# Masks added by VectorE instead of TensorE, and the first half's centring matmul before the stage barrier

**Profiler page.** One profiled execution on the slowest core, in us unless ns is written; L12 is line 12 of the kernel. 1 busy time (PEld: TensorE's weight loads), 2 busy tenths in 40 slices (PEclk: granted clock), 3 DMA queues, 4 the chain that ended last, 5 costly groups with the idle time before them and its releaser, 6 DMA issues.

```text
span 552.9 us, 11633 instructions; the slowest of 8 cores (546.4 to 552.9 us)
## 1 busy us (share of the span) xinstructions
PE 526.2 (95%) x4486; PEld 405.7 (73%) x4486; DVE 373.4 (68%) x701; ACT 343.7 (62%) x681; POOL 215.4 (39%) x234
## 2 busy tenths in 40 slices
PE   6989999999999988999999999999999899999897
PEld 5777877787755556788899888997755598566585
DVE  1596657656665556777787666674477689749985
ACT  1575766566556666677776666666376576339785
POOL 3254544445323654233333222224220329107933
PEclk8899999999999999999999999999999999999999
DMA  7941222222200000000000000020260000001200
GB/s 213 277 130 56 73 64 60 59 65 79 64 1 6 5 2 0 1 1 2 1 0 3 1 1 1 0 79 1 66 262 0 1 1 1 2 1 68 84 2 19
DMA packets 12430, 24.23 MB, mean 44 GB/s; under 512 B 4320, under 2 KB 5944, under 8 KB 11992
## 3 DMA queue, kind: packets, MB, share of 16 engines
q1 hardware_dynamic: 12376, 23.49, 13.8%
HBM read 22.95 MB, written 0.28 MB: 42 GB/s over the span
## 4 chain that ended last, share of the span: by engine, by line
PE 74%; DVE 11%; ACT 4%; issue 3%; PEldq 3%; POOL 1%; DMA 1%; PEld 1%; SPq 0%; POOLq 0%; DVEq 0%; ACTq 0%
PE ps L316 11%; PE ps L317 10%; PE ps L318 10%; PE ps L1015 6%; PE ps L714 5%; PE ps L691 5%; DVE moe_hl L312 4%; PE ps L726 3%; PE ps L702 3%; PEldq L441 3%; DMA wv<-in_wv 1%; POOL prob L2309 1%; PE ps L671 1%; PE ps L829 1%; PE ps L688 1%
## 5 line engine op out<-in xcount | busy, mean ns | idle before, releaser
L2373 POOL TENSOR_SCALAR prob<-prob,rsum 128x128 f32<-128x128 f32 (+3 forms) x64 | 47.9, 748 | 117.4 <-DVE rsum L1612 117.4
L312 DVE TENSOR_TENSOR pTl<-ps,pTh 128x512 fp32r<-128x512 f32 (+2 forms) x96 | 50.2, 551 | 46.2 <-ACT pTh L2123 45.9
L1953 ACT ACTIVATE uT<-ps,gshift,grstd 128x1024 f32<-128x1024 f32 (+1 forms) x32 | 36.8, 1151 | 43.5 <-PE ps L714 43.3
L2291 POOL TENSOR_TENSOR prob<-prob,sum 128x512 f32<-128x512 f32 x32 | 34.3, 1072 | 69.1 <-DVE sum L1453 62.8
L2123 ACT ACTIVATE pTh<-ps 128x512 fp32r<-128x512 f32 (+2 forms) x96 | 43.7, 490 | 24.7 <-PE ps L1015 24.2
L2114 ACT ACTIVATE prob<-ps,nmax 128x128 f32<-128x128 f32 (+3 forms) x64 | 47.6, 744 | 8.3 <-DVE nmax L1606 8.2
L312 DVE TENSOR_TENSOR moe_hl<-moe_h,moe_hh 128x512 fp32r<-128x512 f32 x48 | 47.8, 1021 | 7.3 <-ACT moe_hh L2195 5.5
L1435 DVE TENSOR_REDUCE max<-ps 128x8 f32<-128x512 f32 x32 | 22.0, 688 | 39.4 <-PE ps L691 39.4
L1606 DVE TENSOR_REDUCE nmax<-ps 128x1 f32<-128x128 f32 (+3 forms) x64 | 47.8, 748 | 0.2 <-PE ps L1005 0.2
L1015 PE MATMUL ps<-ident,prob 128*128 128x128 f32 x288 | 43.2, 277 | 0.9 <-POOL prob L2373 0.8
L1015 PEld LDWEIGHTS ps<-ident,prob 128*128 128x128 f32 x288 | 33.1, 140 | 10.2 <-POOL prob L2373 6.4
(11 more groups left out here) (355 smaller groups left out, 1382.5 us busy)
## 6 DMA issues: line engine op xcount, KB each, us to landing
xwin<-in_xwin SPq DMA_DIRECT2D x32, 256.0 KB, 2.7
moe_w<-in_moe_w SPq DMA_DIRECT2D x2, 2048.0 KB, 11.3
X<-in_x SPq DMA_DIRECT2D x4, 512.0 KB, 8.2
moe_cb<-rows SPq DMA_DIRECT2D x4, 512.0 KB, 5.3
wqkvT<-in_wqkv SPq DMA_DIRECT2D x1, 1536.0 KB, 11.9
moe_w<-in_moe_w SPq DMA_DIRECT2D x2, 512.0 KB
taps<-in_taps SPq DMA_DIRECT2D x1, 928.0 KB
wmaskf<-in_wmask SPq DMA_DIRECT2D x1, 512.0 KB
```

The costliest lines, as they stand in the source:

```text
L312: return eng.tensor_tensor(dst, whole, high.bitcast(F32), ALU.subtract)
L1953: act.activation(dst.rearrange("p h s q -> p s h q"), src.rearrange("p u (m h q) -> p (u m) h q", h=H0, q=QB), ACT.Identity, bias=gshift[: ...
L2373: pool.tensor_scalar(pr, pr, rsum2[:, s % 4:s % 4 + 1], 1.0, ALU.mult, ALU.mult).then_inc(nm_done, 1)
```

**Timings so far.**

| what | before |
|---|---|
| time, median of 3 (lowest to highest) | 549.87 us (549.38 to 550.67) |
| the profiled execution | 554.72 us, span of the slowest core 552.9 us |
| spans of the 8 cores | 546.4 to 552.9 us |
| granted TensorE clock of the cores | 0.994 to 1.0 |
| busy over the span, PE / DVE / ACT / POOL | 95% / 68% / 62% / 39% |
| chain that ended last: PE / DVE / ACT | 74% / 11% / 4% |
| DVE on one group of stage 1: max, subtract, sum, invert, add heads | 0.69, 0.69, 0.68, 0.20, 0.30 us |
| starts of the scores (L691) of successive groups, 60.8 to 150.3 us, on that chain | 3.57 to 5.48 us apart, 21 steps, mean 4.26 us |
| busy tenths of DVE in the 8 slices from 55 us to 166 us | 6, 5, 6, 6, 6, 5, 5, 5 |
| end of the expert stage on that chain: barrier, then centring | 435.33 to 437.46 us waiting at L441, 437.51 us L949 x4, 1.98 us |

**Reference program.**

```python
# L0: attention of each pixel over its 5x5 neighbourhood, 8 heads
scores = jnp.einsum('ngdhw,ngdhwk->nghwk', qh, kh)
scores = jnp.where(m_win[None, None], scores, -jnp.inf)
att = jax.nn.softmax(scores, axis=-1)
...
# L2: causal attention over 1024 tokens, 8 heads of 128
attn = jnp.einsum('bhqc,bhkc->bhqk', q, k) * SCALE
attn = jnp.where(causal_mask, -jnp.inf, attn)
attn = jax.nn.softmax(attn, axis=-1)
...
t = t + _L2_attn_ref(_ln_t(t), ...)   # _ln_t: (v - mean) / sqrt(var + eps)
t = t + _L2_ffn_ref(_ln_t(t), ...)    # top 2 of 8 experts
t = t + _L3_attn_ref(_ln_t(t), ...)
```

**Modification.**

- Stage 1: for groups 8 to 31 the mask matmul is dropped; VectorE adds the mask (f32) to the bank ahead of the maxima. Groups 0 to 7 stay.
- Stage 3, second half of the tokens: the mask matmul of each tile is dropped; VectorE adds the mask to the 128 diagonal columns ahead of the maximum.
- End of stage 3: what the second half's residual needs besides the last weighted sum is computed ahead of it, so that three VectorE instructions after the last matmul become one.
- Ends of stage 3 and of the first expert stage: TensorE does the first half's centring matmul ahead of the barrier, in place of idle matmuls (10 become 2, 6 become none), and the norm that follows does only the second half's after it.

```diff
-                    pe.matmul(ps[:, n % 2, :], identb[:], wmask[:, (i > 0) + (i == NB - 1), :], start=True, stop=False)
+                    on_pe = n < MASKS_ON_PE
+                    if on_pe:
+                        pe.matmul(ps[:, n % 2, :], identb[:], wmask[:, (i > 0) + (i == NB - 1), :], start=True, stop=False)
...
-                                           start=False, stop=(s == NB - 1))
+                                           start=not on_pe, stop=(s == NB - 1 or not on_pe))
...
+            def centre_first_half(added):
+
+                pe.wait_ge(xo_done, added)
+                pe.matmul(ps[:, 0, :], centre[:], XO[:, 0:HALF], start=True, stop=True).then_inc(mean_mm, 1)
...
-                    pe.matmul(ps[:, i, :], centre[:], src[:, x], start=True, stop=True).then_inc(mean_mm, 1)
+                    if one or i == 1:
+                        pe.matmul(ps[:, i, :], centre[:], src[:, x], start=True, stop=True).then_inc(mean_mm, 1)
...
-                        in_parts(pe, dst, qh[:, p, qs], ql[:, p, qs], xh[:, c:c + w], xl[:, c:c + w], stop=not last)
-                        if last:
+                        mm = in_parts(pe, dst, qh[:, p, qs], ql[:, p, qs], xh[:, c:c + w], xl[:, c:c + w], stop=not last or hf == 1)
+                        if last and hf == 0:
                             mm = pe.matmul(dst[:, w - P:w], identr[:], cmask[:], start=False, stop=True)
...
-                idle(10, 0)
+                pe.wait_ge(ex_done, TILES)
+                centre_first_half(1)
+                idle(2, 1)
                 end_stage(pe, k)
...
-                idle(6, 0)
+                pe.wait_ge(g_out, UNITS1)
+                centre_first_half(3)
                 end_stage(pe, k)
...
+                    if n >= MASKS_ON_PE:
+                        link(dve.tensor_tensor(ps[:, n % 2, :], ps[:, n % 2, :], wmaskf[:, (i > 0) + (i == NB - 1), :], ALU.add))
...
+                    if hf == 1:
+                        w = (t + 1) * P // 2
+                        own = ps[:, 2 * (s % 2) + 1, w - P:w]
+                        link(dve.tensor_tensor(own, own, cmask[:].bitcast(F32), ALU.add))
                     dve.tensor_reduce(nmax2[:, s % 8:s % 8 + 1], scored(s), AX.XY, ALU.max, negate=True).then_inc(mx_done, 1)
...
-                add_heads(1)
-                dve.wait_ge(xo_done, 2)
-
-                link(dve.tensor_scalar(dev[:, 0, :], XO[:, 0:HALF], side[:, 1:2], None, ALU.mult))
-                dve.scalar_tensor_tensor(XO[:, HALF:N], XO[:, HALF:N], side[:, 0:1], dev[:, 0, :], ALU.mult, ALU.add)
+                dve.wait_ge(xo_done, 1)
+                link(dve.tensor_scalar(dev[:, 1, :], XO[:, HALF:N], bproj[:], side[:, 0:1], ALU.add, ALU.mult))
+                link(dve.scalar_tensor_tensor(dev[:, 0, :], XO[:, 0:HALF], side[:, 1:2], dev[:, 1, :], ALU.mult, ALU.add))
+                dve.wait_ge(pv_mm, H2 * 2)
+                dve.scalar_tensor_tensor(XO[:, HALF:N], ps[:, 7, :], side[:, 0:1], dev[:, 0, :], ALU.mult, ALU.add)\
+                   .then_inc(xo_done, 1)
                 end_stage(dve, k)
```

More of the change, by code:

```diff
@@ L464, in build @@
         HIGH_AT = 16
+        MASKS_ON_PE = 8
         MASKS_AT = 11
@@ L1433, in below_max @@
                     wait(dve, pt_mm, n - 3)
+                    i = n % NB
+                    if n == MASKS_ON_PE:
+                        dve.wait_ge(d_const, 16 * (len(W_CONST) + 1))
+                        dve.wait_ge(d_mask, 16)
+                    if n >= MASKS_ON_PE:
+                        link(dve.tensor_tensor(ps[:, n % 2, :], ps[:, n % 2, :], wmaskf[:, (i > 0) + (i == NB - 1), :], ALU.add))
                     s = ps[:, n % 2, :].rearrange("p (j k) -> p j k", k=KB)
@@ L1587, in stage3 @@
                 wait_loaded(dve, 2)
+                dve.wait_ge(masks_ready, 1)
                 low_fold(2)
@@ L1605, in maxima @@
                     wait(dve, sc_mm, s + 1)
+                    hf, g, t = tile_of(s)
+                    if hf == 1:
+                        w = (t + 1) * P // 2
+                        own = ps[:, 2 * (s % 2) + 1, w - P:w]
+                        link(dve.tensor_tensor(own, own, cmask[:].bitcast(F32), ALU.add))
                     dve.tensor_reduce(nmax2[:, s % 8:s % 8 + 1], scored(s), AX.XY, ALU.max, negate=True).then_inc(mx_done, 1)
@@ L1620, in low_probT, with add_heads @@
                         low(dve, pTl[:, u % 2, keys, q], turn, pTh[:, u % 2, keys, q]).then_inc(t_low[bank], 1)
[L1622 to L1626, removed]
+                def add_heads():
+                    dve.wait_ge(pv_mm, H2)
+                    x = XO[:, 0:HALF]
+                    dve.scalar_tensor_tensor(x, ps[:, 6, :], bproj[:], x, ALU.add, ALU.add).then_inc(xo_done, 1)
                 made = len(FIRST_MADE)
@@ L1642, in stage3 @@
                     if s == 4 * H2 + PV_LAG:
-                        add_heads(0)
-                add_heads(1)
-                dve.wait_ge(xo_done, 2)
-                link(dve.tensor_scalar(dev[:, 0, :], XO[:, 0:HALF], side[:, 1:2], None, ALU.mult))
-                dve.scalar_tensor_tensor(XO[:, HALF:N], XO[:, HALF:N], side[:, 0:1], dev[:, 0, :], ALU.mult, ALU.add)
+                        add_heads()
+                dve.wait_ge(xo_done, 1)
[4 more added lines that the diff above has]
+                   .then_inc(xo_done, 1)
                 end_stage(dve, k)
@@ L1703, in add_experts @@
                     x = XO[:, m.cols[t]]
-                    dve.tensor_tensor(x, ps[:, 4 + t, :], x, ALU.add)
+                    dve.tensor_tensor(x, ps[:, 4 + t, :], x, ALU.add).then_inc(xo_done, 1)
                 weigh(0)
```

**Estimate beforehand.** The prediction took TensorE to bound both attention stages. Its terms, 5 (stage 1) + 3 (stage 3) + 3.4 (norms) = 11.4 us off 549.87 us, less 1 us for new waits, gave 539.5 us, range 535.5 to 545.

**Effect.** New time over old: 0.9834, so faster.

The kernel after takes 541.33 us (median of 4 runs, 540.59 to 542.15); beside it on the same chip the kernel before takes 550.27 us (549.38 to 551.99). The ratio is 0.9834, with a 95% interval of 0.9805 to 0.9863: 8.9 us less. The time is that of the slowest core, and one core can stand out: in the profiled execution of before it had a granted clock of 0.994 and a span 5 to 6.5 us longer than the rest. All of that lies ahead of group 8 (the ninth), whose scores start there at 51.94 us and at 45.2 to 46.6 us on the other cores; its granted clock was 0.88 over the first 28 us. Over the cores with a granted clock of 0.9985 or more, the median span went from 546.8 us to 538.6, 8.2 us less.

A forecast was written before the change was run, and what follows sets the result against it.

The forecast's parts named there:

- TensorE bounds both stages: Both attention stages: TensorE, busy 95% of the span, sets the pace; work leaving it shortens the kernel if VectorE keeps up.
- Stage 1, 7.2 us off TensorE: Stage 1: dropping the mask matmul frees about 0.30 of 0.31 us in each of 24 groups, 7.2 us.
- Stage 1, 2.2 us given back by VectorE: Stage 1: VectorE's added 0.69 us per group makes it level with TensorE in plainest steps; 5 of 7.2 us counted.
- Stage 3, 3 us: Stage 3: dropping the mask matmul saves 0.11 us in each of 32 tiles, 3.5 us, of which 3 counted.
- The norms, 2.0 and 1.4 us: First norm: second centring 1.0 us sooner, 2.0 in all; second norm: idle matmuls become one centring, one leaves path, 1.4.
- One more us for new waits: Whole kernel: 1 us taken back from the summed gain of 11.4 us for new waits.
- The strongest other way, VectorE as the pacer of stage 1 at 559 us: Stage 1: each of 24 groups takes VectorE's whole 0.69 us, 16 us lost against 6.4 won elsewhere; slower: chance 0.04.

**Why the prediction was right in its direction and range, and where it was off.**

**The outcome and its cause.** The change made the kernel 8.9 us faster by the medians (541.33 us against 550.27) and 8.2 us by the spans of the cores at full clock (538.6 against 546.8). The main cause is that TensorE, busy for 95% of the span and the engine that sets the pace in both attention stages, lost 24 mask matmuls of 0.21 us and 32 of about 0.1 us, and two norms come to their variances sooner, by 1.70 and 1.28 us. VectorE's adds in stage 1 took 2.4 us of it back. Done alone, stage 1's masks saved 2.7 us of span, stage 3's 2.9 and the norms' part 2.75, in sum the whole. The forecast was 539.5 us, with 535.5 to 545; it expected 11.4 us less, and 10.4 after a deduction for new waits. The measured 541.33 us lie inside the range, 1.8 us above the forecast; the sum itself, without the deduction, was 3.2 us too high against the spans, 2.5 of them in stage 1.

**TensorE bounds both stages: right.** With stage 1's masks left out on both engines, TensorE is busy for 107.67 us of a window of 109, and for 108.03 of 110 in the kernel after, while VectorE goes from 73 to 88 us.

**Stage 1, 7.2 us off TensorE: mis-sized.** This term is the larger part of the miss. The prediction took off 0.30 us a group, nearly all of the 0.31 us between the mask matmul's start and the first score matmul's. Without any masks from group 8 on (groups are counted from 0), the stretch to stage 2 took 109.03 us where before took 113.96: 4.9 us, or 0.21 a group. The 0.1 us that remain stay without the mask matmul: from the four transposes ahead to the scores it was 0.80 us and is 0.58, and the weight loads are idle for 0.17 us ahead of the scores' even now (0.32 before). 0.21 us is what 512 bf16 columns take TensorE when matmuls follow each other: the ten idle matmuls at the end of stage 3 of the kernel before take 2.34 us with the last one's 0.38, so that they start 0.218 us apart:

```profile
382.41 2.34 PE L808 MATMUL ps<-identb 128*128 128x512 bf16 x10
```

The Trainium skill, page "TensorE: Matmul & The Clock Gate", section "Step-by-step: what each phase is for", has back-to-back matmuls of 512 columns start about 216 ns apart. The trace agrees, with 0.218 us.

**Stage 1, 2.2 us given back by VectorE: right in size, only in part in place.** The adds cost 2.4 us (111.44 us of the kernel after less 109.03 without masks). The prediction took it off as a lump, because in the plainest steps (from one group's scores to the next's in 3.57 us) VectorE's 3.25 us of work would stand level with a step of 3.27. Of the six such steps from group 8 on, three lost nothing (3.57 to 3.35 and 3.38 us), two lost 0.1 us (3.45 and 3.46), and one, from group 11 to 12, took 4.08. A group's scores wait only for the subtraction of the group two before it, so VectorE may lag in one group and catch up in the next. Most of the loss sits where VectorE has more than its usual work ahead of the thing that TensorE needs next. It pads the next image ahead of the steps 11 to 12 and 18 to 19, and its addition to X, for which TensorE's next values wait, comes late: these steps take 4.1 and 5.9 us with the adds, 3.4 and 5.3 without, 1.3 us of the 2.4. After the last group no other scores fill TensorE's time, and VectorE's half of the weighted sums comes 0.7 us later. The other 0.35 us are for the most part three steps with 0.1 us each. Putting the masks of groups 10, 18 and 31 back on TensorE gave 0.96 us of stage 1 back (111.44 to 110.48 us): the step 11 to 12 and the flush came back whole, less what two mask matmuls cost, and group 18's mask gave nothing, as its add stands behind the addition to X that TensorE waits for and not ahead of it. So the net of stage 1 was 2.5 us and not 5.

The price of one add was right: it was taken as 0.69 us, and the adds of 512 columns took 0.70 us each (698 ns in the mean of 24). The Trainium skill, page "VectorE: DVE Perf Modes", section "The TRN2 errata — SBUF-src ops pay a fixed extra latency per instruction", gives an addition in fp32 (N + 151)/0.96 ns, which is 691 ns for 512 columns. The trace agrees within 1%, with adds that read PSUM and write it.

**Stage 3, 3 us: right, slightly high.** 2.71 us in the trace of the kernel after and 2.68 in that of the kernel with this part alone, by 0.107 us a tile in a typical unit of four tiles. The prediction took 0.11 us in 32 tiles, 3.5 us, and counted 3. Up to the last transposes of the second unit (296.86 us on core 0 of the kernel before, 295.26 after) it gained 0.4 us, where eight tiles at 0.107 would give 0.9. TensorE's weight loads wait there, between 257 and 297 us, for GpSimd's scaled scores for 3.0 us in 9 places, where it was 1.4 in 4; over all of stage 3 it is 8.0 us in 22 and was 6.4 in 17, so that the whole rise lies in these units. That fits a later VectorE; that it is the cause was not tested.

**The norms, 2.0 and 1.4 us: right, slightly high.** They gave 1.70 and 1.28 us. At the first, the centring behind the barrier starts 0.84 us sooner after the last weighted matmul (1.85 us instead of 2.69), held by the early centring and the idle matmuls as forecast, where 1.0 was expected; and one centring less ahead of the variances gives 0.86, where 1.0 was expected too. At the second it is 0.41 and 0.87, where 0.4 and 1.0 were forecast.

**One more us for new waits: not needed outside stage 1.** From the first norm's variances to the last down matmul of the experts both kernels take 42.26 us, and from the second norm's to the end 110.94 and 110.97.

**The strongest other way, VectorE as the pacer of stage 1 at 559 us: did not happen.** In 20 of the 24 groups VectorE was idle before its mask add and waited for TensorE's scores, 14.9 us in all:

```profile
DVE ps L1451 <- PE ps L694: 14.9, 20, 1.9
```

**What to carry to other kernels.**

What a matmul costs a busy TensorE is what the pair around it gains when it goes. Here that was 0.21 us and not the 0.31 us between starts. Compare the distance between the neighbours with it and without it, not from its start to its successor's, as the successor's weight load may have its own gap that stays. When work moves to an engine with spare time, its mean load says whether it will be the pacer; what it will cost is read in the few groups in which that engine already has extra work ahead of something that the bounding engine needs, and in the flush, where no other group's work covers it. There the work can stay where it was, if it is the work that stands ahead of the late instruction on its engine: read the order of that engine first, as one of the three masks put back here stood behind it and gave nothing.

**What the runs showed of the hardware that was not expected.**

On the chip on which each part was tried alone the mean granted clock of most cores was 0.94, but the loss was not spread over the program. In the trace of the kernel without stage 1's masks (core 0) it was 1.00, the full 2.4 GHz, up to 390 us; TensorE had been busy for 158.22 of the 160 us ahead of the fall. From 395 to 425 us it was 0.81 in every stretch of 5 us, a steady value between the full level and half of it, the one of 1.2 GHz; behind that it was 0.60 to 0.81. In the traces with one part of the change alone it fell at 397 to 399 us, 12 to 13 us behind the first norm's first variance matmul, as here. It did not take every core: with stage 3's masks moved alone, cores 4 and 5 went to 0.81 from 400 us on while cores 6 and 7 of the same die kept 1.00 with the same program. What decides which cores fall is not shown.

What lies ahead of the fall could therefore be compared with the kernel after, whose clock did not fall. With stage 1's masks moved, stage 1 from group 8 on took 111.42 us on core 4, whose clock fell later on, and 111.44 in the kernel after; stages 2 and 3 up to the last weighted sum took 220.24 us in the kernel without stage 1's masks, and 220.19 in the kernel after. At the same time the medians of whole executions differed by 18 us for the same kernel (567.68 and 549.32 us for the kernel before).
